# A state-space layer and a feed-forward layer on one core: softplus by one function, fewer products on GpSimd, joined powers, a split last block

**Trace summary.** One profiled execution on the slowest core, in us unless ns is written; L12 is line 12 of the kernel. 1 busy time (PEld: TensorE's weight loads), 2 busy tenths in 40 slices (PEclk: granted clock), 3 DMA queues, 4 the chain that ended last, 5 costly groups with the idle time before them and its releaser, 6 DMA issues.

```text
span 987.5 us, 14609 instructions
## 1 busy us (share of the span) xinstructions
PE 870.2 (88%) x4410; PEld 637.7 (65%) x4410; DVE 888.9 (90%) x1167; ACT 834.4 (84%) x1689; POOL 884.7 (90%) x431
## 2 busy tenths in 40 slices
PE   8297668999899989999899989999899989687996
PEld 3154445668756866668656767668666776566885
DVE  3498999999999899999999999999999899999930
ACT  3876777799789998899988998899988998799765
POOL 2499899998999999999999999999999999999920
PEclk9698788999999989999999999999999999899999
DMA  7345544554445636645456544555455443333201
GB/s 229 109 153 187 155 141 156 173 170 153 143 153 186 192 107 188 183 148 173 133 171 198 161 146 144 195 173 158 121 174 178 154 161 107 76 81 79 74 3 42
DMA packets 87582, 143.98 MB, mean 146 GB/s; under 512 B 11088, under 2 KB 24912, under 8 KB 87504
## 3 DMA queue, kind: packets, MB, share of 16 engines
q1 hardware_dynamic: 87232, 142.53, 46.2%
q10 hardware_dynamic: 272, 0.52, 0.1%
HBM read 138.30 MB, written 4.72 MB: 145 GB/s over the span
## 4 chain that ended last, share of the span: by engine, by line
POOL 35%; issue 23%; DVE 18%; ACT 12%; PE 11%; DMA 1%; DVEq 0%; POOLq 0%; ACTq 0%
POOL dbu L457 21%; POOL gg L470 9%; DVE dA L774 4%; DVE h L774 4%; PE pa L855 3%; PE pc L855 2%; POOL du L484 2%; ACT dA L569 2%; DVE gd L807 2%; PE y L866 2%; DVE dA L767 2%; PE pb L855 1%; POOL dbu L451 1%; DVE h L767 1%; ACT dev L506 1%
## 5 line engine op out<-in xcount | busy, mean ns | idle before, releaser
L457 POOL TENSOR_TENSOR dbu<-du,bbc 128x1024 f32<-128x1024 f32 x224 | 524.9, 2372 | 0.1
L569 ACT ACTIVATE dA<-delta,A 128x512 f32<-128x512 f32 x448 | 298.6, 686 | 72.5 <-DVE gd L807 35.8
L470 POOL TENSOR_TENSOR gg<-h,cbc 128x1024 f32<-128x1024 f32 x96 | 227.8, 2373 | 22.8 <-DVE h L774 21.6
L866 PE MATMUL y<-ident,gd 128*128 128x128 f32 x1280 | 187.0, 278 | 30.5 <-DVE gd L807 29.8
L807 DVE TENSOR_TENSOR gd<-dA,cbc 128x512 f32<-128x512 f32 x280 | 183.6, 679 | 11.6 <-PE y L866 11.6
L866 PEld LDWEIGHTS y<-ident,gd 128*128 128x128 f32 x1280 | 153.4, 144 | 62.0 <-DVE gd L807 33.9
L774 DVE TENSOR_TENSOR_SCAN dA<-dA,dbu 128x512 f32<-128x512 f32 x160 | 188.6, 1214 | 1.4 <-ACT dA L569 0.7
L774 DVE TENSOR_TENSOR_SCAN dA<-dA,state,dbu 128x512 f32<-128x512 f32 x120 | 148.4, 1274 | 0.1
L774 DVE TENSOR_TENSOR_SCAN h<-dA,dbu 128x512 f32<-128x512 f32 x96 | 113.0, 1209 | 7.7 <-ACT dA L569 7.3
L855 PE MATMUL pb<-x1T,w 128*128 128x256 f32 x416 | 103.7, 393 | 9.9 <-ACT hid L721 8.2
L855 PE MATMUL pb<-w,hid 128*128 128x256 f32 x480 | 109.9, 380 | 1.7 <-issue 1.2
(11 more groups left out here) (159 smaller groups left out, 1376.8 us busy)
## 6 DMA issues: line engine op xcount, KB each, us to landing
bbc<-bc_rows SPq DMA_DIRECT2D x224, 256.0 KB, 3.7
cbc<-bc_rows SPq DMA_DIRECT2D x224, 256.0 KB, 3.6
xT<-in_xT SPq DMA_DIRECT2D x8, 512.0 KB, 5.3
xz<-in_xT SPq DMA_DIRECT2D x8, 512.0 KB, 5.0
out<-y SPq DMA_DIRECT2D x16, 256.0 KB, 2.3
bbc<-bc_rows SPq DMA_DIRECT2D x32, 128.0 KB, 3.2
cbc<-bc_rows SPq DMA_DIRECT2D x32, 128.0 KB, 3.1
w<-in_w SPq DMA_DIRECT2D x2, 1024.0 KB, 8.7
```

The lines of the kernel that those rows point to most:

```text
L457: nc.gpsimd.tensor_tensor(dbu[:, t % DB_RING, :].rearrange("p (a l) -> p a l", a=2), du[:, slot_of(s, 2 * half)], bbc[:, t % B_RING, :].un ...
L470: nc.gpsimd.tensor_tensor(gg[:, j % GG_RING, :].rearrange("p (a l) -> p a l", a=parts), h[:, j % H_RING, :].rearrange("p (a l) -> p a l", ...
L569: nc.scalar.activation(dA[:, i % DA_RING, :], delta[:, slot_of(s, k), b, :], ACT.Exp, scale=A[:, k, n:n + 1]).then_inc(s_da, 1)
L866: step = nc.tensor.matmul(y[:, at[0], at[1]:at[1] + P], src[:, a * width + tb * P:a * width + (tb + 1) * P], ident[:], start=fresh, stop=T ...
```

**Old kernel.**

- median of three runs: 989.91 us (989.45 to 990.65)
- the profiled execution, its own time: 989.38 us
- span of that profile: 987.5 us
- PE busy: 870.2 us (88%)
- DVE busy: 888.9 us (90%)
- ACT busy: 834.4 us (84%)
- POOL busy: 884.7 us (90%)
- granted TensorE clock, mean: 0.953

**Reference program.**

```python
def _forward(hidden_states, in_proj_w, conv_w, conv_b, x_proj_w, dt_proj_w, dt_proj_b, A_log, D, out_proj_w):
    xz = hidden_states @ in_proj_w.T
    x, z = jnp.split(xz, 2, axis=-1)
    xc = jnp.transpose(x, (0, 2, 1))
    xc = causal depthwise conv of xc with 4 taps + conv_b
    u = jnp.transpose(jax.nn.silu(xc), (0, 2, 1))
    dt_low, Bp, Cp = jnp.split(u @ x_proj_w.T, [16, 32], axis=-1)
    dt = dt_low @ dt_proj_w.T + dt_proj_b
    delta = jax.nn.softplus(dt + dt_proj_b)
    A = -jnp.exp(A_log)
    dA = jnp.exp(jnp.einsum('bld,dn->lbdn', delta, A))
    dBu = jnp.einsum('bld,bln,bld->lbdn', delta, Bp, u)
    # for each position: state = dA * state + dBu;  y = sum over the 16 states of state * C
    y = y + u * D
    y = y * jax.nn.silu(z)
    return y @ out_proj_w.T

x = _layernorm(x + _forward(x, ...))                 # x: (4, 1024, 256); DI = 512; 16 states
h = relu(x @ w1 + b1)                                # width 1024
x = _layernorm(x + h @ w2 + b2)

```

**Patch.** ScalarE makes `delta` by one Softplus activation from the PSUM bank, and the eight operations of each block that made it go away with their semaphores; the wait of the next dt matmul is for `delta` itself. GpSimd multiplies 5 of 16 states by C and VectorE 11 (before 6 and 10); the ring of `h` has 3 buffers (before 2) and that of `y2` 3. In units 0 to 5 the LayerNorm-1 variances of the first half and the four LayerNorm-2 variances of the unit before are raised to the power in one instruction. The last 256 rows are finished as two blocks of 128 rows with banks of their own, and their means and variances come from bn_stats and bn_aggr on VectorE. Nearly every place in the tables is new.

```diff
-DA_RING, DB_RING, H_RING, GD_RING, GG_RING, B_RING, C_RING = 3, 4, 2, 6, 2, 4, 4
-
-
-POOL_STATES = (0, 3, 5, 8, 10, 13), (0, 3, 5, 8, 10, 13)
-
-
-
-X_PE, X_ACT = (0, 1, 4, 4), (4, 6, 12, 13)
-CONV_PE, U_ACT = (1, 1, 1, 2, 5, 8, 9, 11), (9, 9, 19, 19)
-XD_PE, XD_ACT = (17, 18), 29
-DT_PE, DT_ACT = (27, 27, 33, 37), (36, 36, 36, 37, 37, 41, 41, 42, 42, 46, 47, 48)
-DT_DVE, LN_ACT, DELTA_DVE = (35, 36, 41, 42, 42, 49, 49, 49), (52, 52), (50, 50, 51, 52)
-DU_GP = (54, 54, 54, 58)
-FIRST_X_PE, FIRST_X_ACT = (11, 12, 12, 12), (3, 3, 3, 10)
+DA_RING, DB_RING, H_RING, GD_RING, GG_RING, B_RING, C_RING = 3, 4, 3, 6, 2, 4, 4
+
+
+POOL_STATES = (0, 3, 6, 9, 12), (0, 3, 6, 9, 12)
+
+
+
+X_PE, X_ACT = (0, 0, 4, 6), (3, 5, 11, 18)
+CONV_PE, U_ACT = (0, 0, 0, 0, 7, 8, 12, 14), (9, 9, 21, 21)
+XD_PE, XD_ACT = (18, 19), 28
+DT_PE, DT_ACT = (27, 32, 44, 44), (41, 41, 53, 53)
+DU_GP = (47, 47, 55, 60)
+FIRST_X_PE, FIRST_X_ACT = (5, 5, 10, 11), (18, 21, 21, 22)
 FIRST_TAP_DVE = (0, 1, 2)
-FIRST_CONV_PE, FIRST_U_ACT = (15, 17), (6, 10, 13, 27)
-FIRST_DT_PE, FIRST_DT_ACT = (31, 48, 50, 60), (29, 35, 38, 39, 40, 43, 46, 46, 57, 50, 58, 63)
-FIRST_DT_DVE, FIRST_LN_ACT, FIRST_DELTA_DVE = (4, 9, 9, 15, 25, 41, 53, 58), (44, 66), (19, 21, 65, 65)
-FIRST_DU_GP = (32, 36, 70, 72)
+FIRST_CONV_PE, FIRST_U_ACT = (12, 14), (21, 26, 26, 26)
+FIRST_DT_PE, FIRST_DT_ACT = (20, 34, 51, 57), (31, 35, 41, 53)
+FIRST_DU_GP = (36, 52, 91, 91)
 
 XT_SP, ROWS_SP, XZ_SP = 20, 36, 40
-Z_PE, Z_ACT = (20, 21, 51, 53), (32, 32, 55, 61)
-LAST_Z_PE, LAST_Z_ACT = (2, 3, 20, 20), (24, 24, 36, 36)
-
-UD_ACT, OPEN_PE, EV_ACT = (-19, -19), 3, (38, 39)
-YT_PE, GATE_DVE = (35, 36), (43, 44)
-ACC_VE, ACC_POOL = 1, 4
-
-O_PE, POW1_GP, N1_ACT = ((11, 12), (14, 15)), (25, 31), ((26, 26, 26), (34, 42, 45))
-T_PE, T_ACT = (18, 39), ((30, 30, 30), (46, 46, 46))
-F1_PE, F1_ACT = ((23, 25, 29, 30), (42, 45, 49, 51)), ((32, 35, 36, 37), (48, 51, 52, 56))
-F2_PE = ((33, 33, 34, 34), (56, 56, 59, 61))
-POW2_GP, N2_ACT, OUT_SP = (70, 111), ((75, 76, 77), (116, 122, 122)), (82, 120)
-E1_ACT, E2_ACT = (21, 26), (43, 69)
-V1_ACT = ((23, 23, 25), (27, 27, 29))
-V2_ACT = ((68, 68, 70), (81, 93, 107))
-
-END_O_PE = ((6, 7), (11, 13), (39, 40), (71, 72))
-END_E1_ACT = (16, 20, 49, 79)
-END_V1_ACT = ((16, 16, 17), (26, 31, 32), (49, 50, 54), (79, 79, 81))
-END_V2_ACT = ((46, 51, 60), (63, 65, 69), (103, 104, 106), (118, 118, 118))
-END_POW1_GP = (19, 33, 60, 83)
-END_N1_ACT = ((18, 19, 19), (33, 37, 37), (60, 60, 60), (82, 82, 82))
-END_T_PE = (15, 32, 56, 95)
-END_T_ACT = ((22, 22, 22), (41, 41, 41), (61, 65, 68), (85, 89, 96))
-END_F1_PE = ((19, 20, 22, 23), (35, 37, 42, 51), (58, 62, 66, 70), (97, 99, 109, 112))
-END_F1_ACT = ((26, 28, 30, 32), (43, 46, 51, 55), (68, 71, 72, 75), (93, 102, 102, 104))
-END_F2_PE = ((25, 25, 29, 32), (54, 54, 54, 54), (74, 74, 75, 93), (116, 116, 120, 120))
-END_E2_ACT = (40, 63, 98, 117)
-END_POW2_GP = (63, 73, 93, 115)
-END_N2_ACT = ((80, 82, 85), (92, 100, 107), (111, 114, 115), (119, 120, 125))
-END_OUT_SP = (68, 90, 114, 125)
+Z_PE, Z_ACT = (24, 24, 51, 53), (32, 32, 62, 62)
+LAST_Z_PE, LAST_Z_ACT = (7, 21, 28, 29), (28, 28, 32, 41)
+
+UD_ACT, OPEN_PE, EV_ACT = (3, -17), 3, (38, 38)
+YT_PE, GATE_DVE = (36, 39), (43, 44)
+ACC_VE, ACC_POOL = 1, 7
...
+O_PE, N1_ACT = ((9, 9), (15, 15)), ((24, 26, 26), (37, 37, 44))
+
+POW_GP = ((23,), ())
+POW1_GP = ((), (29,))
+T_PE, T_ACT = (21, 43), ((28, 29, 30), (47, 47, 48))
+F1_PE, F1_ACT = ((25, 27, 30, 31), (44, 47, 50, 53)), ((32, 33, 35, 37), (50, 52, 56, 57))
+F2_PE = ((32, 32, 33, 33), (56, 56, 58, 59))
+N2_ACT, OUT_SP = ((86, 87, 98), (96, 108, 122)), (98, 127)
+E1_ACT, E2_ACT = (18, 24), (43, 64)
...
+END_POW_GP = ((20,), (), ())
+END_POW1_GP = (22, 44, 68)
...
+FIN_O_PE = (72, 85)
+FIN_E1_ACT = (75, 81)
+FIN_R1_DVE = (90, 90)
+FIN_M1_ACT = (79, 84)
+FIN_POW1_GP = (82, 97)
+FIN_N1_ACT = (87, 89)
+FIN_T_PE = (98, 109)
+FIN_T_ACT = (91, 91)
+FIN_F1_PE = (116, 116, 116, 118)
+FIN_F1_ACT = (95, 105, 112, 114)
+FIN_F2_PE = (120, 120)
+FIN_E2_ACT = (116, 124)
+FIN_R2_DVE = (110, 124)
+FIN_M2_ACT = (119, 124)
+FIN_POW2_GP = (110, 124)
+FIN_N2_ACT = (122, 124)
+FIN_OUT_SP = (95, 123)
...
+def due_final(s, q, tasks):
+
+    return [part for part, slot in enumerate(tasks) if QS * (s - LAST) + q == slot]
...
-        sp_t = sb("sp_t", [P, KT, L])
         delta = sb("delta", [P, 3, 2, L])
...
+        rs = sb("rs", [P, 8])
+        rs2 = rs[:, 0:4].rearrange("p (a t) -> p a t", a=2)
+        rs1 = rs[:, 4:8].rearrange("p (a t) -> p a t", a=2)
...
+        def final_bank(stage, t):
+
+            return {"o": (dA[:, 2, :], y[:, 0, :]), "turn": (y[:, 1, :], dA[:, 0, :]),
+                    "f1": (pa[:], pc[:], dA[:, 1, :], dA[:, 2, :]), "f2": (pb[:], y[:, 1, :])}[stage][t]
...
-                    for w, p, _ in due_rows(s, q, single(POW1_GP), single(END_POW1_GP)):
+                    for w, _, _ in due_rows(s, q, POW_GP, END_POW_GP):
+                        low, high = 0 if w else 4, 6 if w < LAST - 1 else 4
+                        if w:
+                            gp.wait_ge(s_eps2, 2 * w)
+                        if w < LAST - 1:
+                            gp.wait_ge(s_eps1, 2 * w + 1)
+                        nc.gpsimd.tensor_tensor(rs[:, low:high], rs[:, low:high], mhalf[:, low:high],
+                                                ALU.pow).then_inc(s_rs, 1)
+                    for w, p, _ in due_rows(s, q, POW1_GP, single(END_POW1_GP)):
                         gp.wait_ge(s_eps1, 2 * w + p + 1)
-                        nc.gpsimd.tensor_tensor(rs1[:, p], rs1[:, p], mhalf[:], ALU.pow).then_inc(s_rs1, 1)
-                    for w, p, _ in due_rows(s, q, single(POW2_GP), single(END_POW2_GP)):
+                        nc.gpsimd.tensor_tensor(rs1[:, p], rs1[:, p], mhalf[:, 0:2], ALU.pow).then_inc(s_rs1, 1)
+                    for w, p, _ in due_rows(s, q, ((), ()), single(END_POW2_GP)):
                         gp.wait_ge(s_eps2, 2 * w + p + 1)
-                        nc.gpsimd.tensor_tensor(rs2[:, p], rs2[:, p], mhalf[:], ALU.pow).then_inc(s_rs2, 1)
+                        nc.gpsimd.tensor_tensor(rs2[:, p], rs2[:, p], mhalf[:, 0:2], ALU.pow).then_inc(s_rs2, 1)
+                    for t in due_final(s, q, FIN_POW1_GP):
+                        gp.wait_ge(s_feps1, t + 1)
+                        nc.gpsimd.tensor_tensor(rs1[:, 1, t:t + 1], rs1[:, 1, t:t + 1], mhalf[:, 0:1],
+                                                ALU.pow).then_inc(s_frs1, 1)
+                    for t in due_final(s, q, FIN_POW2_GP):
+                        gp.wait_ge(s_feps2, t + 1)
+                        nc.gpsimd.tensor_tensor(rs2[:, 1, t:t + 1], rs2[:, 1, t:t + 1], mhalf[:, 0:1],
+                                                ALU.pow).then_inc(s_frs2, 1)
...
-            link(nc.scalar.activation(ln1[:], one[:], ACT.Ln))
...
-                    for v, at in due(s, q, DT_ACT, first=FIRST_DT_ACT):
-                        c, part = divmod(at, 3)
-                        m = KT * v + c
-                        at = slot_of(v, c)
-                        t = sp_t[:, c, :]
-                        if part == 0:
-                            act.wait_ge(s_dt, m + 1)
-                            if v:
-                                act.wait_ge(s_delta, KT * v)
-                            nc.scalar.activation(t, dt_bank(c), ACT.Abs).then_inc(s_t, 1)
-                            nc.scalar.activation(delta[:, at, c % 2, :], dt_bank(c), ACT.Relu).then_inc(s_t, 1)
-                        elif part == 1:
-                            act.wait_ge(s_t, 2 * m + 2)
-                            nc.scalar.activation(t, t, ACT.Exp, scale=-1.0).then_inc(s_te, 1)
-                        else:
-                            act.wait_ge(s_te, m + 1)
-                            nc.scalar.activation(dt_bank(c), t, ACT.Identity, bias=one[:, 0:1]).then_inc(s_w, 1)
-                    for v, pair in due(s, q, LN_ACT, first=FIRST_LN_ACT):
-                        act.wait_ge(s_te, KT * v + 2 * pair + 2 if v == 0 else KT * (v + 1))
-                        for c in (2 * pair, 2 * pair + 1):
-                            if v == 0:
-                                act.wait_ge(s_spv, c + 1)
-                            elif c < 2:
-                                act.wait_ge(s_spv, KT * v + c + 3)
-                            else:
-                                act.wait_ge(s_delta, KT * v + c - 1)
-                            nc.scalar.activation(dt_bank(c), sp_t[:, c, :], ACT.Ln, bias=one[:, 0:1]).then_inc(s_ln, 1)
+                    for v, c in due(s, q, DT_ACT, first=FIRST_DT_ACT):
+                        act.wait_ge(s_dt, KT * v + c + 1)
+                        nc.scalar.activation(delta[:, slot_of(v, c), c % 2, :], dt_bank(c),
+                                             ACT.Softplus).then_inc(s_delta, 1)
...
+                    for t in due_final(s, q, FIN_E1_ACT):
+                        act.wait_ge(s_fo, t + 1)
```

(160 more changed lines are left out.)

120 lines of the change are left out of this document (67 added, 53 removed).

**Estimate beforehand.** The prediction took TensorE, GpSimd and VectorE as level, with TensorE setting the pace after 4 us a unit. From 990 us it took 32 for eight units, 7 for the start and 5 for the end: 946 us, range 930 to 968.

**Effect.** Run time went down by 4.0%.

The changed kernel takes 949.78 us (948.9 to 950.67), the kernel before in the same runs 989.68 us: a ratio of 0.9601 (0.9589 to 0.9614), 4.0% faster. The spans of the two profiles are 947.4 and 987.5 us.

What follows compares the result with a forecast made beforehand.

Steps and rivals of the forecast that it cites:

- the loss at 5 to 6 us a unit: In each of 8 units, VectorE and GpSimd were each to have 5 to 6 us less work.
- 38 us of GpSimd: GpSimd was to lose 16 products by C of 2.37 us each, 38 us over the kernel.
- TensorE, GpSimd and VectorE are level, so all three must be able to follow: Middle of the run: busy 97, 98 and 96 of 100 us, so time falls only as far as all three can follow.
- way to the slower side: New places hold TensorE's in-order queue behind late softplus blocks; a 7 us stall per unit would leave 1,002 us; slower: 0.03.
- TensorE can follow for 4 us of a unit and then sets the pace: In a unit of about 109 us, TensorE's busy time holds a little waiting, so it can follow for 4 us.
- 8 units give 32 us: All eight units together were to save 32 us, with TensorE able to follow for 4 us in each.
- The start gives 7 us: First delta shrinks from 26.3-35.2 us to nearer 2 us, the second pair shortens; TensorE's queue absorbs part, leaving 7 us.
- Finishing 128 rows at a time gives 5 us: In the 48 us end, finishing 128 rows at a time overlaps part of the chain; TensorE busy for 38 limits it to 5 us.
- The joined powers take away waits: Joined powers and the third h buffer were to take away waits of GpSimd, counted as part of the 32 us.
- Table loads: ScalarE loses four of five operations per block, some 80 us, but may reload its table more often.

**Why the prediction was right in its sum, and where its steps missed.**

The forecast was 946 us (930 to 968), faster; 949.8 us were measured. That the sum came so near is luck: the start gave 6.8 us more than forecast (13.8 for 7), the eight units 5.8 less (26.2 for 32) and the end 5 less (nothing for 5).

**The main cause.** The kernel is 40 us shorter because GpSimd multiplies 5 of 16 states by C in place of 6, at places that fit this (the slots at which each engine, in program order, takes its other tasks), and because softplus is one activation. 24 of the 40 us come from the six middle units, 6 from the first, 14 from the start; the last unit takes 4.6 back. In the middle units GpSimd was the engine that the others waited for: 61% of the chain of waits of a unit before, 110 us busy of 113. With all the rest of the change in place, but GpSimd multiplying 6 of 16 states and TensorE taking its products after 4 slots, not 7, a middle unit took 113.8 us and the kernel 981.4; with 5 of 16 and 7 slots it takes 108.9 us and the kernel 949.8. These 4.9 us belong to the pair, as 5 of 16 with 4 slots was not run; but with 6 of 16 GpSimd was busy for 109.6 us of a unit, more than the 108.9 that the unit takes now. The third buffer of `h` was not run by itself either.

Softplus by one activation gives the start (first scan at 31.1 in place of 44.8 us with it alone, of which about 12 us are its own, see below), and by itself nothing in the middle (113.7 us; kernel 978.9). It takes off VectorE 7 us a unit, and the products that VectorE takes over cost 2 us of them back (102.9 to 104.9 busy). That they would not have fitted without it follows from the unit of the kernel before (109.9 busy of 113.3, and 2 more is above 108.9) and was argued, not run. The forecast put the loss at 5 to 6 us a unit for each of the two engines; its own 38 us of GpSimd are 4.7 a unit. Measured were 5.0 for VectorE and 5.1 for GpSimd.

**"TensorE, GpSimd and VectorE are level, so all three must be able to follow": not refuted, but incomplete.** It left out the places, and they are not a detail. Softplus and 5 of 16 states at the old places made a middle unit 123.1 us long and the kernel 6% slower than before; 6 of 16 at the new ones 126.0 us. With softplus in, taking 4.3 us off GpSimd at the old places, with nothing else moved, gave 1.3 us. The load and the order of the work yield only together. The forecast's way to the slower side was near to this: TensorE's in-order queue held behind late softplus blocks, priced at 7 us a unit. Queues were held, but by other things. At the old places ScalarE's decays waited most for VectorE's products (72 us in five units), at the new places with 6 of 16 states GpSimd waited for TensorE (43 us), and a middle unit was 14 and 17 us longer than the 108.9 of the changed kernel.

**"TensorE can follow for 4 us of a unit and then sets the pace": the size held, the mechanism half.** A middle unit fell by 4.1 us. Leaving out another 3.3 us of GpSimd's work and 4.4 of VectorE's brought 1.6 us, down to 107.3, with TensorE busy 106.1 at full clock: it stands close under the unit, as far as this busy time is work and no waiting. But it does not set the pace alone. With half of the second feed-forward product left out, TensorE was busy for 5 us less and a unit took 109.9 us, no less than 108.9; the granted clock, 1.00 in the changed kernel, was 0.98 and 0.95 in two units of that one execution. The 2.7 us between its busy time and the unit are waits round the loop of rings.

**"8 units give 32 us": seven did, the eighth gave back.** Unit 0 fell by 6.4, the six middle ones by 24.4, together 30.8; the last rose by 4.6, to 115.0, so the eight gave 26.2. I had spread the middle's gain over all eight. But the last unit makes no softplus for a next one, so VectorE loses nothing there (109.1 us busy of 110.4 before, 109.2 with softplus alone) and still takes over products: 111.8 us busy, more than the whole unit before. That alone would be a rise of at least 1.4 us. The places raise it too: with softplus alone at the old places the last unit took 111.2 us, with 6 of 16 states at the new ones (4 slots) 114.7, with 5 of 16 at the old ones 118.3; with the last 256 rows finished as one group it was 114.8, so it is not the split block. In this unit TensorE was busy for 92 of 115 us, and the granted clock was 0.90 where it had been 0.97. Which place costs what is left is open.

**"The start gives 7 us": 13.8 in the profile, of which about 12 are the change's.** The term was too small by 5 us. The first delta came 10 us earlier. 7.0 of them are the chain, 8.9 us that shrank to 1.9 (load and Softplus, 23.3 to 25.2). 1.2 come from the table load, which now runs while ScalarE would wait for TensorE's product, as it did for 1.22 us before. The last 1.8 lie ahead of both and are chance: the first four products of TensorE took 3.73 us in the profile of the kernel before and 1.98 us in that of the changed one, and of six kernels with the changed start five showed 3.44 to 3.78 us and a first scan at 32.4 to 32.9 us. The second pair of blocks, whose Abs, Relu and Exp stood on ScalarE ahead of the first decays, was the rest: before, the first decay started at 43.3 us, 8 us behind the first delta; after, all four blocks are done 3.0 us behind the first, and the first decay starts 4.3 us behind it. I had let TensorE's queue absorb that. It did not lie ahead of the first scan. Softplus alone, at the old places, reaches 31.1 us, also with 1.98 us for the four products; in both kernels the first product then waits for the B row's DMA.

**"Finishing 128 rows at a time gives 5 us": the split gives 5.8, the end 0.** With the last 256 rows whole the end took 47.7 us, with the split 41.9. But at the new places the feed-forward of the group before starts 5.8 us later against the last scan (1.3 us behind it with the last rows whole, 4.5 ahead of it in the kernel before), and the end stands where it was (42.0); that this delay is what took the gain is argued from the two traces. A term was right, and a loss of its size was missed beside it.

**"The joined powers take away waits": not measurably.** With single powers a middle unit took 109.1 us, the kernel 950.6 us, a ratio of 0.9615 (0.9597 to 0.9633) against 0.9601 (0.9589 to 0.9614).

**Table loads: the price was small.** ScalarE had four of five operations of a block to lose, some 80 us, and might have reloaded more often; its busy time fell by 75.7 us, and its loads went from 96 to 94, 15 of them for Softplus. Each takes 1283 ns in the trace. The Trainium skill, "ScalarE: Activation LUTs", section "What ACT_TABLE_LOAD costs", gives about 1283 ns for the load and 1380 ns more for a drain, 2.66 us a switch. The load agrees; the drain does not show here: the load at 28.15 us starts 0.02 us behind the last Softplus, the first Exp starts at 29.45, 1.30 us later, and the measurement decides. The Trainium skill, "ScalarE: Activation LUTs", section "Step-by-step: what each stage is for", says that throughput does not depend on the function; the trace agrees, 598 ns for Softplus and 595 for the Relu of before on 512 columns of PSUM.

**What to carry to other kernels.**

Where several engines are level and each runs its queue in order, moving work between them and placing the tasks around it are one change: either half alone may cost more than the whole brings (here +6.3% and +7.4% against -4.0%, and the +7.4% became -0.9% when one place was set to fit). Before costing relief, follow the chain of waits through one period of the steady part, not the share of busy time of the whole; then cost the start, the last period and the end by themselves, since they have other neighbours. When a run of a mixed pair is slow, read the waits for one pair that names a ring and a place: here "GpSimd waits for TensorE" led to one number worth 12 us a unit.

**What the runs showed of the hardware that was not expected.**

In the one execution with a lighter TensorE (a quarter of the feed-forward's work left out), two middle units showed a granted clock of 0.98 and 0.95 in place of 1.00, and the middle units were 1 us longer; that the one led to the other is not shown. GpSimd's power costs by the column: 698 ns for 2 columns, 1010 for 4 and 1320 for 6, where three instructions of 2 would cost 2.1 us. TensorE's first products of 512 columns mostly took 1061 ns each in some executions and 592 ns in others, with the same code, and this moved the first scan by 1.8 us: a first stretch compared between two profiles can be off by that much.
